# One loop body or two: writing a three-window loop with and without its branch for far blocks

**Profiler page.** How to read it: one execution, slowest core, us unless ns; L and a number is a source line. 1 busy time by engine, 2 the same in 40 slices (tenths; PEclk the granted TensorE clock), 3 DMA queues, 4 the chain that set the end, 5 groups by cost and what they waited for, 6 DMA issues and landing times. The chain is left out here.

```text
span 9771.2 us, 108606 instructions
## 1 busy us (share of the span) xinstructions
PE 5420.7 (55%) x23931; PEld 3934.5 (40%) x23932; DVE 5152.7 (53%) x15278; ACT 2111.7 (22%) x3760; POOL 4935.7 (51%) x5343
## 2 busy tenths in 40 slices
PE   5555565555556555555555655665555555555551
PEld 4344344434344443344344443454433443343430
DVE  4455555545556554545455544665555554555559
ACT  2111121111122421111121111361111111111113
POOL 3554555544553455454555555465454444445446
PEclk7666666666667766666666666786666666666665
DMA  7333333333333433333333333353333333333333
GB/s 206 95 96 93 95 98 97 95 93 94 96 98 87 135 98 97 94 97 94 96 99 99 96 97 95 106 177 97 96 97 97 97 97 97 94 94 97 96 90 106
DMA packets 475565, 995.95 MB, mean 102 GB/s; under 512 B 144327, under 2 KB 283577, under 8 KB 474903
## 3 DMA queue, kind: packets, MB, share of 16 engines
q0 software_dynamic: 227376, 635.50, 23.7%
q1 hardware_dynamic: 191508, 305.80, 9.9%
q10 hardware_dynamic: 56402, 51.96, 1.6%
HBM read 922.29 MB, written 70.57 MB: 102 GB/s over the span
## 5 line engine op out<-in xcount | busy, mean ns | idle before, releaser
L979 POOL DMA_INDIRECT e_rows<-table,e_loaded x4704 | 4477.4, 952 | 4435.4 <-PE e_p_mm L1052 2563.7
L1052 PE MATMUL e_p_mm<-e_rows,e_onehot 128*128 128x264 f32 x9408 | 2649.6, 443 | 0.0
L1052 PEld LDWEIGHTS e_p_mm<-e_rows,e_onehot 128*128 128x128 f32 x9408 | 2032.2, 222 | 431.3 <-issue 12.0
L1174 DVE TENSOR_TENSOR e_rows<-e_rows,e_p_e 128x1024 f32<-128x1024 f32 x1176 | 1418.7, 1206 | 0.0
L1025 ACT ACTIVATE e_rows<-e_gap 128x64 f32<-128x64 f32 (+1 forms) x294 | 80.5, 274 | 5588.0 <-DVE e_gap L1332 5588.0
L1263 DVE TENSOR_TENSOR_SCAN e_fwd<-e_mask,e_p_one 64x128 f32<-64x128 bf16 (+1 forms) x294 | 121.9, 415 | 2110.8 <-remote 1752.2
L1166 DVE TENSOR_TENSOR e_onehot<-e_col,e_p_iota 128x512 f32<-128x512 f32 (+1 forms) x1470 | 951.3, 647 | 305.2 <-issue 293.5
L1110 PE MATMUL e_p_small<-ident,e_fwd 64*1 64x64 f32 (+1 forms) x588 | 114.9, 288 | 1659.6 <-DVE e_bwd L1264 986.9
L1045 PE MATMUL e_p_mm<-e_xmsg,e_onehot 128*128 128x264 f32 x1764 | 890.8, 673 | 30.4 <-issue 30.4
L1297 DVE TENSOR_REDUCE e_adst<-e_p_one 128x64 f32<-128x192 f32 (+1 forms) x294 | 122.8, 418 | 1328.3 <-remote 1328.3
L1059 PE MATMUL e_p_one<-ad_parts,e_onehotT 128*128 x5586 | 532.2, 182 | 491.9 <-issue 490.9
(11 more groups left out here) (218 smaller groups left out, 6230.1 us busy)
## 6 DMA issues: line engine op xcount, KB each, us to landing
e_onehotT<-rel_rows SPq DMA_DIRECT2D x294, 608.0 KB
e_rows<-table,e_loaded POOLq DMA_INDIRECT x4704
n_looprow<-table SPq DMA_DIRECT2D x196, 128.0 KB, 2.6
table<-n_row ACTq DMA_DIRECT2D x98, 132.0 KB, 1.9
table<-n_rows_out SPq DMA_DIRECT2D x14, 910.0 KB, 14.4
table<-n_row ACTq DMA_DIRECT2D x98, 130.0 KB, 2.9
n_inputs<-in_x_turned SPq DMA_DIRECT2D x14, 896.0 KB, 13.6
e_mask<-mask_rows SPq DMA_DIRECT2D x196, 64.0 KB
```

Of the source, the lines that this page charges most:

```text
L979: pool.indirect_dma_start(rows[k][:, g, 0:TW], None, table[L], bass.IndirectOffsetOnAxis(ap=idx[k][:, g:g + 1], axis=0)).then_inc(s_gat[k] ...
L1052: ins = nc.tensor.matmul(p_mm[:, bass.ds(region, MW)], onehot[:, g, :], rows[k][:, g, :], start=False, stop=True, skip_group_check=True)
L1174: return nc.vector.tensor_tensor(feats, feats, p_e[:, g4, :].unsqueeze(3).to_broadcast([P, 4, H, C]), ALU.mult)
```

**Timings so far.**

| what | value |
|---|---|
| median of 3 runs | 9767.15 us (9746.9 to 9781.73) |
| the profiled execution, its own time | 9772.95 us |
| span of the profiled execution | 9771.2 us |
| PE busy | 5420.7 us (55%) |
| PE weight loads busy | 3934.5 us (40%) |
| DVE busy | 5152.7 us (53%) |
| ACT busy | 2111.7 us (22%) |
| POOL busy | 4935.7 us (51%) |
| mean granted TensorE clock | 0.683 of full speed |

**Reference program.**

```python
h = (x @ W).reshape(n_nodes, H, C)
alpha = leaky_relu(a_src[src] + a_dst[dst])
m = jax.ops.segment_max(alpha, dst, num_segments=n_nodes)
e = jnp.exp(alpha - m[dst])
denom = jax.ops.segment_sum(e, dst, num_segments=n_nodes)
w = e / denom[dst]
out = jax.ops.segment_sum(w[:, :, None] * h[src], dst, num_segments=n_nodes)
```

**Modification.** The loops of TensorE and VectorE are written twice, one copy with `far_blocks` in each window and one without. At the head of each pass the flags of its three windows are read and added, and a branch chooses the copy. The copy without far code raises the semaphores that the other would have raised. The windows ahead of the loop and behind it keep the branch of their own.

```diff
-            def walk(engine, body):
+            def walk(engine, body, far_apart=False):
...
-                def at(w, k, turns, first=False):
+                def at(w, k, turns, first=False, **how):
...
                 with engine.Fori(1, WINDOWS // BUFS) as i:
-                    for k in range(BUFS):
-                        at(i * BUFS + k, k, i + 1)
+                    if far_apart:
+                        flags = words(engine, WINDOW_ROW, i * (BUFS * WIN) + W_FLAG, BUFS, 2, WIN)
+                        with engine.If(engine.snap(flags[0] + flags[1] + flags[2]) != 0):
+                            for k in range(BUFS):
+                                at(i * BUFS + k, k, i + 1, far=True)
+                        with engine.Else():
+                            for k in range(BUFS):
+                                at(i * BUFS + k, k, i + 1, far=False)
+                    else:
+                        for k in range(BUFS):
+                            at(i * BUFS + k, k, i + 1)
...
-            def words(engine, row, start, n, most):
+            def words(engine, row, start, n, most, apart=1):
...
-                    off_row[row:row + 1, bass.ds(start, n)], engines=[engine.engine], min_val=0, max_val=most,
+                    off_row[row:row + 1, bass.ds(start, n, apart)], engines=[engine.engine], min_val=0, max_val=most,
...
# TensorE
-                    far_blocks(None if first else (k - 1) % BUFS, k, flag, far_count(pe, w), past)
+                    if far:
+                        far_blocks(None if first else (k - 1) % BUFS, k, flag, far_count(pe, w), past)
+                    else:
+                        pe.sem_inc(s_done, 3 * BLOCKS)
...
-                walk(pe, body)
+                walk(pe, body, far_apart=True)
...
# VectorE
-                    flag, = words(dve, WINDOW_ROW, w * WIN + W_FLAG, 1, 2)
+                    if far:
+                        flag, = words(dve, WINDOW_ROW, w * WIN + W_FLAG, 1, 2)
...
-                    far_blocks(None if first else (k - 1) % BUFS, k, flag, far_count(dve, w), count(dve, w * (1 + BLOCKS)), past)
+                    if far:
+                        far_blocks(None if first else (k - 1) % BUFS, k, flag, far_count(dve, w), count(dve, w * (1 + BLOCKS)),
+                                   past)
+                    else:
+                        wait_apart(dve, st["extras"], past)
+                        dve.sem_inc(s_turn, 3 * BLOCKS)
+                        dve.sem_inc(s_step, 1 + BLOCKS)
+                        dve.sem_inc(s_ones, 1)
...
-                walk(dve, body)
+                walk(dve, body, far_apart=True)
```

More of the change, by code:

```diff
@@ L933, in at @@
                     if isinstance(w, int):
-                        body(w, k, turns, ago, first)
+                        body(w, k, turns, ago, first, **how)
                     else:
-                        body(w if engine is nc.gpsimd else engine.snap(w), k, engine.snap(turns), ago, first)
+                        body(w if engine is nc.gpsimd else engine.snap(w), k, engine.snap(turns), ago, first, **how)
                 for w in range(BUFS):
@@ L1090, in far_blocks, with body @@
                         pe.sem_inc(s_done, per * BLOCKS)
-                def body(w, k, turns, ago, first):
+                def body(w, k, turns, ago, first, far=True):
                     now, past = ago(0), ago(1)
```

**Effect.** New time over old: 1.0022, so close to no change.

The changed kernel took 9798.07 us (median of 39 runs, 9762.59 to 9834.18) against 9775.94 us of the kernel before in the same sessions (39 runs); the ratio is 1.0022, with a 95% interval of 1.0013 to 1.0032. That is 22 us more; the forecast was 9,200 us.

The account below looks back on a forecast made before the run. The prediction took VectorE's wait for its own instructions as the bound: 14 us saved less 7 us cost, net 7 us in each of 93 passes, some 650 us, shaved to 550, giving 9,200 us (range 8,450 to 9,950).

Parts of the forecast that it names:

- VectorE waits for its own instructions.: In the loop over windows, VectorE's 42.7 us idle time per 87.9 us pass was read as waiting for instructions.
- The saving, 14 us a pass: In VectorE's loop, taking skipped far code, roughly a third of the text, off the path saves a third of 42.7 us.
- The cost, 7 us a pass: At the head of each pass, one more jump of the 3.52 us kind and perhaps as much again until the stream catches up.
- The way to the other side, 10,500 us: Jump to second copy and return to head each cost 10.84 us, losing 8 us a pass; slower by over 0.3%: chance 0.25.

**Why the prediction was wrong.**

**The main cause.** The period of a window is set by a cycle that the change does not touch: a burst of 16 gathers on GpSimd (19.8 us), then 3.2 us until VectorE's reduction of the looked-up values can start, then 6.1 us through VectorE and TensorE until the first products release the next burst; 29.1 us by medians, the same before and after. With all gathers replaced by plain DMAs, nearly the same bytes moved and the loop text of VectorE and TensorE untouched, the kernel took 6704.02 instead of 9731.69 us, and with half of them replaced 7772.86 instead of 9812.92 us. With all far code taken out of the loops and no jump put in its place it took 9787.44 instead of 9812.92 us, though the loops then fetched almost no instructions.

**"VectorE waits for its own instructions."** This step failed. The prediction saw that TensorE's lookups had started 11 us before the reduction that waits only for them (3023.70 and 3035.16 us), and concluded that TensorE could not be the cause. But the signal was what came late, not the matmul: in that window the last lookup's record ends at 3023.87 us and its semaphore's update, in the same trace, stands at 3035.14. The label "remote" said just that: a semaphore was updated, and no instruction ended near that moment. That the waits recur in every pass did not mark them as fetching either, since the gathers recur in every pass too. And the trace of before spoke against it: the loops of the first and third layer fetched 1 and 6 packets of instructions in the stretches looked at, those of the second 154, yet a window took 29.9 us in the first layer and 29.8 us in the second.

**The saving, 14 us a pass.** It was sized as a third of all of VectorE's idle time in a pass, since far code was counted as a third of the text. Taking the far code out alone measured 25 us over 93 passes, 0.3 us a pass (ratio 0.9968, 0.9944 to 0.9992). With half of the gathers replaced the loops without far code were worth 166 us, 1.8 us a pass.

**The cost, 7 us a pass.** It was sized as one more jump of 3.52 us and as much again, and it was nearly right as a stall, in part by luck: a head wait of that kind stood in the second layer alone. The wait at the head of the pass rose from a mean of 0.9, 3.5 and 1.0 us in the three layers to 8.1, 8.3 and 8.5 us, 6.5 us more on average, and the idle time before the one-hots by 626 us. What failed is the step from the stall to the end: VectorE had to wait for the burst anyway, so the scan, the reduction and the copy behind the head waited 615 us less between them. Of the sum of the four waits 11 us remained.

**The way to the other side, 10,500 us.** It charged 10.84 us for each of two jumps and put both on the path. That 10.84 us was a wait for TensorE's signal, whose update stands at 4040.57 us, 2.9 us behind the last gather of a burst, and not the price of a jump; the head of the pass with both jumps cost about 8 us, and the time moved by 22 us.

**What stays open.** The 22 us (1.0022, 1.0013 to 1.0032) are 0.24 us a pass. Windows behind the head take 30.73 us against 30.67 before, with a standard error of 0.1 us each, so one trace does not place them. By what route a burst on GpSimd holds TensorE's signals was not tried. That it takes the gathers is shown, and that the landing of as many bytes by plain DMAs of fixed rows does not do it; the gathers' scattered rows and GpSimd's own part in issuing them were not told apart.

**What to carry to other kernels.**

Before a wait is charged to an engine's own text, set the end of the wait against every other engine's timeline: here it stood 3.2 us (median) behind the last gather. Idle time is a gain only if nothing else ends at the same moment; ask what the engine would wait for next if the stall were gone. A matmul's record ending early is no proof that its consumer could start: the semaphore's update is the moment that counts.

**What the runs showed of the hardware.**

- TensorE's signals were late while GpSimd issued a burst of gathers, and only TensorE's. In the kernel before the last lookup of a window ended inside a burst in 246 of 294 windows, and its signal came 9.2 us later (median); VectorE's and ScalarE's signals from inside a burst were at most 0.01 us late (140 and 241 of them, on the semaphores whose updates the trace holds in full). Without gathers all 294 lookups had their signal within 0.02 us: one that ended at 3015.34 us had it at 3015.35, while plain DMAs moved about 355 GB/s. With half of the gathers the lookups mostly fall behind the burst, and 253 of 294 had theirs within 0.1 us.
- A jump at the head of a loop cost little or much by what was already there. In the kernel before the head cost 0.9, 3.5 and 1.0 us in three layers of like text, with 0, 5 and 0 packets of 8,192 bytes a pass on the instruction queue; with the flags and a jump over a second copy it cost 8.1 to 8.5 us with six packets a pass in every layer. In the pass whose head waited 8.13 us (4018.44 to 4026.57 us), 1.1 us lie before the head's first record, 1.0 us in reading the flags, 4.1 us between the record of the branch to the second copy and the next instruction's (4020.49 to 4024.58 us), and 2.0 us in reading the window's words behind it. The Trainium skill, "Runtime: NRT & Kernel Launch", section "Instruction fetch mechanics", says that a taken branch to text outside the pages at hand must fetch before it goes on; the trace agrees, with these 4.1 us, in which two packets came on the instruction queue (4021.26 and 4022.65 us).
